# Second-layer edge weights as fp32 products on two row tiles of 64, and a double-buffered one-hot

### Which function is being tuned?

```python
h = jnp.maximum(_layernorm(x), 0.0)
...
h_s = s @ lin1_ws * a / sqrt(64);  h_v = einsum('nci,cd->ndi', v, lin1_wv) * a / sqrt(32)
hid = silu(edge_scalars @ fc_w1 / sqrt(64))        # (E, 64)
w = hid @ fc_w2 / sqrt(64)                         # (E, 224): w1 64, w2 64, w3 32, w4 32, w5 32
es = h_s[edge_src];  ev = h_v[edge_src];  e0, e1 = edge_attr[:, :1], edge_attr[:, 1:4]
m_s1 = w1 * es * e0;  m_s2 = w4 * (ev . e1) / sqrt(3)
m_v1 = (w2 * es) e1;  m_v2 = w3 * ev * e0;  m_v3 = w5 * cross(ev, e1) / sqrt(2)
agg_s, agg_v = segment_sum(concat(m_s...), dst), segment_sum(concat(m_v...), dst)
...
y = x + gated(sc(h) + linear2(agg_s, agg_v))
```

### Which lines change?

The weights are computed in one fp32 product per tile with 64 rows of contraction, where before each tile had two fp32r products of 128 rows (high and low parts of the hidden values against two parts of `fc2`). Two tiles of a pair use the upper and the lower 64 rows of TensorE; `BLOCKS` pairs them so that the tiles of a pair lie in different PSUM banks, and the host orders the edge scalars accordingly. The split of `fc2`, two of the three Silu calls and both subtractions are gone. The one-hots get a second buffer, so that they wait for the readers of two steps before. The cut diff leaves out semaphore declarations only.

```diff
@@ -63,6 +62,11 @@
+BLOCKS = ((2, 4), (0, 5), (1, 3))
...
@@ -87,7 +91,7 @@
         k = dict(
             ident=sb("ident", [P, P]), iota=sb("iota", [P, SLOTS]),
             wv=sb("wv", [P, 4, OUTS]), ws=sb("ws", [P, 2, OUTS]),
-            fc1=sb("fc1", [P, P]), fc2=sb("fc2", [P, 2, WNUM], F32R),
+            fc1=sb("fc1", [P, P]), fc2=sb("fc2", [P, WNUM]),
             l1s=sb("l1s", [P, P]), l1v=sb("l1v", [VEC, VEC]),
             scs=sb("scs", [P, 2, OUTS]), scv=sb("scv", [VEC, OUTS]),
             a=sb("a", [P, NODE_TILES]),
...
@@ -151,7 +154,7 @@
             wv, ws = k["wv"], k["ws"]
             to = [
                 (k["fc1"][0:64, 0:64], fc_w1), (k["fc1"][64:128, 64:128], fc_w1),
-                (fc2_in[0:64, :], fc_w2), (fc2_in[64:128, :], fc_w2),
+                (k["fc2"][0:64, :], fc_w2), (k["fc2"][64:128, :], fc_w2),
                 (k["l1s"][0:P:2, 0:64], lin1_ws), (k["l1s"][1:P:2, 64:128], lin1_ws),
                 (k["scs"][0:P:2, 0, :], sc_ws), (k["scs"][1:P:2, 1, :], sc_ws),
                 (ws[32:64, 0, :], lin2_ws[64:96, :]), (ws[64:96, 0, :], lin2_ws[64:96, :]),
...
@@ -245,10 +248,6 @@
             for c, row, i, sign in CROSS:
                 w = wv[row:row + NV, c, NV * i:NV * i + NV]
                 dve.tensor_scalar_mul(w, w, sign / math.sqrt(2.0))
-
-            dve.tensor_copy(k["fc2"][:, 0, :], fc2_in[:, :]).then_inc(s_chain, 1)
-            dve.wait_ge(s_chain, 8 + 2 * nch)
-            dve.tensor_sub(k["fc2"][:, 1, :], fc2_in[:, :], k["fc2"][:, 0, :].bitcast(F32))
 
         @block.tensor
         def _(pe):
...
@@ -514,8 +513,8 @@
         idx=sb("idx", [P, RING, STEP_TILES], I32),
         rows=sb("gathered", [P, RING, STEP_TILES, FEAT]),
         est=sb("edge_stream", [P, RING, EST_COLS]),
-        hid2=sb("hidden_parts", [P, 2, 2, PAIRS * P], F32R),
-        hot=sb("onehot", [P, STEP_TILES, SLOTS]),
+        hid=sb("hidden", [P, 2, PAIRS * P]),
+        hot=sb("onehot", [P, 2, STEP_TILES, SLOTS]),
         s=sb("weighted_onehot", [P, 2, STEP_TILES, 4, SLOTS]),
         msg=sb("messages", [P, 2, STEP_TILES, MSG]),
         sums=sb("sums", [P, 2, SUMS]),
...
@@ -625,11 +622,7 @@
                 u = n % 2
                 scale = 1.0 / math.sqrt(64.0)
                 ps = b["hid_ps"][:, 0:PAIRS * P]
-                act.activation(b["hid2"][0:64, u, 0, :], ps[0:64, :], ACT.Silu, scale=scale)
-                act.activation(b["hid2"][64:128, u, 1, :], ps[64:128, :], ACT.Silu, scale=scale)\
-                   .then_inc(b["high_ok"], 1)
-                act.wait_ge(b["high_ok"], step + 1)
-                act.activation(ps, ps, ACT.Silu, scale=scale).then_inc(b["hid_ok"], 1)
+                act.activation(b["hid"][:, u, :], ps, ACT.Silu, scale=scale).then_inc(b["hid_ok"], 1)
 
             def copy_sums(half, i, n):
                 step = RING * i + n
...
@@ -658,7 +651,7 @@
                     for c in range(4):
                         at = PAIRS * P + 4 * t + c
                         last = act.activation(
-                            b["s"][:, n % 2, t, c, :], b["hot"][:, t, :], ACT.Copy,
+                            b["s"][:, n % 2, t, c, :], b["hot"][:, n % 2, t, :], ACT.Copy,
                             scale=b["est"][:, n % RING, at:at + 1])
                 last.then_inc(b["s_act_ok"], 1)
 
...
@@ -681,14 +674,15 @@
         @block.vector
         def _(dve):
 
-
             def onehots(i, n):
                 step = RING * i + n
                 if n >= 1:
-                    dve.wait_ge(b["s_ok"], 2 * step)
-                    dve.wait_ge(b["s_act_ok"], step)
+                    dve.wait_ge(b["hid_ok"], step + 1)
+                if n >= 2:
+                    dve.wait_ge(b["s_ok"], 2 * step - 2)
+                    dve.wait_ge(b["s_act_ok"], step - 1)
                 dve.tensor_tensor(
-                    b["hot"][:, :, :],
+                    b["hot"][:, n % 2, :, :],
                     b["hid_ps"][:, IOTA_AT:IOTA_AT + SLOTS].unsqueeze(1).broadcast_to([P, STEP_TILES, SLOTS]),
                     k["rel"][:, bass.ds(step * STEP_TILES, STEP_TILES)].unsqueeze(2)
                     .broadcast_to([P, STEP_TILES, SLOTS]), ALU.is_equal).then_inc(b["hot_ok"], 1)
...
@@ -708,7 +702,7 @@
                 dve.tensor_tensor(
                     b["s"][:, n % 2, 2 * p:2 * p + 2, :, :],
                     ea[:, 2 * p:2 * p + 2, :].unsqueeze(3).broadcast_to([P, 2, 4, SLOTS]),
-                    b["hot"][:, 2 * p:2 * p + 2, :].unsqueeze(2).broadcast_to([P, 2, 4, SLOTS]), ALU.mult)\
+                    b["hot"][:, n % 2, 2 * p:2 * p + 2, :].unsqueeze(2).broadcast_to([P, 2, 4, SLOTS]), ALU.mult)\
                     .then_inc(b["s_ok"], 1)
 
             def messages(i, n, left):
...
@@ -740,15 +734,6 @@
                 vectors(slice(U_FY, U_FZ + 1, 3), W_F, slice(1, 3))
                 vectors(slice(U_FX, U_FX + 1), W_F, slice(0, 1)).then_inc(b["msg_ok"], 1)
 
-            def split(i, n, t):
-                step = RING * i + n
-                if t == 0:
-                    dve.wait_ge(b["hid_ok"], step + 1)
-                u = n % 2
-                first, second = ((slice(0, 64), slice(64, 128)), (slice(64, 128), slice(0, 64)))[t]
-                dve.tensor_sub(b["hid2"][second, u, t, :], b["hid_ps"][first, 0:PAIRS * P],
-                               b["hid2"][first, u, t, :].bitcast(F32)).then_inc(b["split_ok"], 1)
-
             def add(half, base):
                 a = k["acc"][:, :, bass.ds(base, SLOTS)]
                 out = b["out_ps"][0:OUTS, 0:2 * P].rearrange("p (a n) -> p a n", a=2)
...
@@ -772,9 +757,6 @@
                     weigh(i, n + 1, 1)
                 if n >= 1:
                     at = bases(2 * step - 2, 2)
-                if left >= 2:
-                    split(i, n + 2, 0)
-                    split(i, n + 2, 1)
                 if n >= 1:
                     if n >= 2:
                         dve.wait_ge(b["out_mm"], step - 1)
...
@@ -814,22 +793,26 @@
                 pe.wait_ge(b["est_in"][n % RING], 16 * (i + n // RING + 1))
                 pe.wait_ge(b["hot_ok"], step if n >= 1 else 1)
                 if n >= 1:
-                    pe.wait_ge(b["split_ok"], 2 * step)
+                    pe.wait_ge(b["hid_ok"], step)
                 pe.matmul(b["hid_ps"][:, 0:PAIRS * P], k["fc1"][:, :], b["est"][:, n % RING, 0:PAIRS * P],
                           start=True, stop=True).then_inc(b["hid_mm"], 1)
 
             def weights(i, n):
                 step = RING * i + n
-                pe.wait_ge(b["split_ok"], 2 * step + 2)
+                pe.wait_ge(b["hid_ok"], step + 1)
                 pe.wait_ge(b["s_ok"], 2 * step + 2)
                 if n >= 1:
                     pe.wait_ge(b["msg_ok"], step)
-                for t in range(STEP_TILES):
-                    p, half = divmod(t, 2)
-                    for part in range(2):
+                for p, tiles in enumerate(BLOCKS):
+                    for half, t in enumerate(tiles):
+                        r = slice(64 * half, 64 * half + 64)
+                        if t == 3:
+                            pe.wait_ge(b["w_first"], step + 1)
                         last = pe.matmul(b["w_ps"][:, t * BANK // 2:t * BANK // 2 + WNUM],
-                                         b["hid2"][:, n % 2, half, p * P:(p + 1) * P], k["fc2"][:, part, :],
-                                         start=part == 0, stop=part == 1)
+                                         b["hid"][r, n % 2, p * P:(p + 1) * P], k["fc2"][r, :],
+                                         start=True, stop=True)
+                        if t == 2:
+                            last.then_inc(b["w_first"], 1)
                 last.then_inc(b["w_mm"], 1)
 
             def sum_tile(n, t):
...
@@ -1052,8 +1035,9 @@
     attr[:NODES] = np.asarray(node_vec1)[:, 0]
     more = TILES * P - EDGES
     tiled = lambda v: np.ascontiguousarray(v.reshape(TILES, P).T)
-    scalars = np.zeros((STEPS, PAIRS, 2, P, NS), np.float32)
+    scalars = np.zeros((STEPS, STEP_TILES, P, NS), np.float32)
     scalars.reshape(-1, NS)[:EDGES] = np.asarray(edge_attr_64)
+    scalars = scalars[:, np.array(BLOCKS)]
     ea = np.pad(np.asarray(edge_attr_4), ((0, more), (0, 0)))
     stream = np.empty((STEPS, P, EST_COLS), np.float32)
     stream[:, :, :PAIRS * P] = scalars.transpose(0, 2, 4, 1, 3).reshape(STEPS, P, PAIRS * P)
```

More of the change, by code:

```diff
@@ L8 @@
 I32 = mybir.dt.int32
-F32R = mybir.dt.float32r
 ALU = mybir.AluOpType
@@ L128, in setup @@
         ones = sb("ones", [P, P])
-        fc2_in = sb("fc2_in", [P, WNUM])
         turned = [ctx.enter_context(nc.psum_tensor(f"turned{n}", [P, nch, P], F32)) for n in range(2)]
@@ L528, in edge_buffers @@
         zeroed=sem("linear2_zeroed"), iota_ok=sem("iota_in_ps"), ea_ok=sem("edge_attributes_in_ps"),
-        high_ok=sem("high_parts_ready"),
         hid_mm=sem("hidden_product_done"), hid_ok=sem("hidden_ready"),
-        split_ok=sem("hidden_split"),
-        w_mm=sem("weights_done"),
```

(8 more changed lines are left out.)

### Where does the old version spend its time?

The page is one execution under the profiler, slowest core; times in us unless marked ns, Lnnn a source line. Parts: engine busy times, 40 slices in busy tenths (PEclk is TensorE's granted clock), DMA queues, the critical chain, the costliest instruction groups (busy, mean ns, idle before and its releaser), DMA issues. The chain is left out here.

```text
span 2248.5 us, 64476 instructions
## 1 busy us (share of the span) xinstructions
PE 2145.8 (95%) x21698; PEld 1912.1 (85%) x21698; DVE 1810.9 (81%) x4202; ACT 1481.3 (66%) x4190; POOL 1535.3 (68%) x1622
## 2 busy tenths in 40 slices
PE   5969999999999999999999999999999999999997
PEld 4758888888888888888888888888888888888885
DVE  5748888888888888888888888888888888888877
ACT  3846666666666666666666666666666666666655
POOL 0257777777777777777777777777777777777726
PEclk9979999999999999999999999999999999999995
DMA  3533333333333333333333333333333333333319
GB/s 114 178 89 93 92 95 92 89 90 90 92 89 90 89 92 90 89 89 89 94 89 89 90 89 93 89 89 90 89 92 90 89 89 91 91 90 89 90 39 288
DMA packets 156092, 217.31 MB, mean 97 GB/s; under 512 B 32640, under 2 KB 128832, under 8 KB 156048
## 3 DMA queue, kind: packets, MB, share of 16 engines
q0 software_dynamic: 77392, 136.17, 22.3%
q1 hardware_dynamic: 78368, 79.81, 12.6%
q10 hardware_dynamic: 288, 0.85, 0.1%
HBM read 200.65 MB, written 16.06 MB: 96 GB/s over the span
## 5 line engine op out<-in xcount | busy, mean ns | idle before, releaser
L583 POOL DMA_INDIRECT gathered<-h_table,src_sb x1563 | 1477.6, 945 | 548.1 <-issue 405.8
L732 DVE TENSOR_TENSOR messages<-weights_ps,gathered 128x576 f32<-128x576 f32 (+2 forms) x1044 | 558.1, 595 | 0.0
L660 ACT ACTIVATE weighted_onehot<-onehot,edge_stream 128x64 f32<-128x64 f32 x2088 | 525.2, 336 | 1.6
L848 PE MATMUL sums_ps_a<-messages,weighted_onehot 128*64 128x160 f32 x6264 | 484.7, 304 | 0.0
L848 PE MATMUL sums_ps_b<-messages,weighted_onehot 128*64 128x160 f32 x6264 | 469.9, 299 | 0.0
L830 PE MATMUL weights_ps<-fc,hidden_parts 128*128 128x224 f32 x3132 | 413.2, 282 | 49.7 <-issue 43.8
L830 PEld LDWEIGHTS weights_ps<-fc,hidden_parts 128*128 128x128 f32 x3132 | 372.1, 193 | 77.7 <-issue 77.6
L848 PEld LDWEIGHTS sums_ps_a<-messages,weighted_onehot 128*64 128x64 f32 x6264 | 407.3, 137 | 30.1 <-issue 0.4
L848 PEld LDWEIGHTS sums_ps_b<-messages,weighted_onehot 128*64 128x64 f32 x6264 | 427.7, 137 | 0.1
L690 DVE TENSOR_TENSOR onehot<-hidden_ps,rel 128x384 f32<-128x384 f32 x261 | 145.4, 557 | 290.5 <-ACT weighted_onehot L660 284.1
L708 DVE TENSOR_TENSOR weighted_onehot<-weights_ps,onehot 128x512 f32<-128x512 f32 x522 | 332.8, 677 | 2.1 <-PE sums_ps_b L848 2.0
(11 more groups left out here) (96 smaller groups left out, 1545.9 us busy)
## 6 DMA issues: line engine op xcount, KB each, us to landing
edge_stream<-in_edge_stream SPq DMA_DIRECT2D x261, 204.0 KB
gathered<-h_table,src_sb POOLq DMA_INDIRECT x1563
xin<-in_x SPq DMA_DIRECT2D x24, 320.0 KB, 3.5
h_table<-rows POOLq DMA_DIRECT2D x24, 320.0 KB, 4.5
x_again<-in_x SPq DMA_DIRECT2D x24, 320.0 KB, 4.6
y<-out_rows SPq DMA_DIRECT2D x24, 320.0 KB, 4.0
dst_i<-in_dst SPq DMA_DIRECT2D x1, 783.0 KB, 6.7
src_sb<-in_src ACTq DMA_DIRECT2D x1, 783.0 KB, 6.7
```

Of the source, the lines that this page charges most:

```text
L583: pool.indirect_dma_start(b["rows"][:, slot, t, :], None, table[:, :], bass.IndirectOffsetOnAxis(ap=of, axis=0)).then_inc(b["rows_in"][slo ...
L660: last = act.activation(b["s"][:, n % 2, t, c, :], b["hot"][:, t, :], ACT.Copy, scale=b["est"][:, n % RING, at:at + 1])
L732: return dve.tensor_tensor(m[:, :, units, :], w[:, :, of:of + NV].unsqueeze(2).broadcast_to([P, STEP_TILES, count, NV]), ev[:, :, comps, : ...
L848: last = pe.matmul(out, lhs, rhs, start=start, stop=stop, skip_group_check=True)
```

### How fast was the old version?

| what | value |
|---|---|
| time, median of 3 runs (range) | 2249.05 us (2246.24 to 2249.28) |
| profiled execution: time, span | 2250.51 us, 2248.5 us |
| mean granted TensorE clock | 0.981 |
| busy, share of the span: PE, PEld | 2145.8 us (95%), 1912.1 us (85%) |
| busy: DVE, ACT, POOL | 1810.9 us (81%), 1481.3 us (66%), 1535.3 us (68%) |
| subtractions for the low part, L749 DVE | 290.0 us busy in 522, 556 ns each |
| one-hots, L690 DVE | 145.4 us busy in 261; idle before them 290.5 us, ended by ACT's L660 in 284.1 us |
| messages on DVE, L732 alone | 558.1 us busy in 1044 |
| one step's three Silu calls at 1006.38 us, ACT | 0.48, 0.48 and 0.47 us |

### What happened to the run time?

Faster: a run takes 3.6% less time than it did.

| | before | after |
|---|---|---|
| time, median (range) | 2249.16 us (2246.24 to 2249.39) | 2167.59 us (2167.23 to 2169.1) |
| profiled execution: span | 2248.5 us | 2165.8 us |
| mean granted TensorE clock | 0.981 | 0.982 |
| last weights burst begins | 2176.82 us | 2094.95 us |
| last gather begins | 2155.39 us | 2091.80 us |

A weights burst is the group of twelve matmul records that a step's six weight products leave in the trace. The ratio is 0.9641, with a 95% interval of 0.9625 to 0.9658: 3.6% faster. Nearly the whole gain lies in front of the last weights burst (81.9 us by the traces).

A forecast was written before the change was run, and what follows sets the result against it. The prediction took GpSimd's gathers to bound the edge pass after the change, at about 7.52 us a step, with TensorE close. From 2249 us it took 68 us for steps and 3 us at the end: 2178 us, range 2162 to 2225.

The forecast's parts named there:

- The one-hot's single buffer delays VectorE and so the weights: Edge pass, late steps: one-hots wait 0.99 us for ScalarE to release their only buffer, delaying messages and the next weights.
- The subtractions and Silu calls gone also help to take VectorE off the path: Edge pass: dropping both subtractions, about 1.1 us of VectorE a step, and two of three Silu calls helps free VectorE.
- TensorE's 7.50 us shrinks because row tiles overlap: Weight products in the edge pass: 12 overlapping fp32 passes of 224 columns take 1.3 us a step against 1.58.
- Gathers alone set the new pace, 7.52 us: GpSimd in the edge pass: six gathers of 1.25 us limit the step, which falls from 7.78 to about 7.52 us.
- 68 us from the steps and 3 us at the end: Edge pass: 0.26 us over 261 steps saves 68 us; GpSimd no longer running a ring ahead saves 3 us more.
- If row tiles did not overlap, 2510 us: Rival for the weight products: 239 ns a pass, 2.87 us a step against 1.58, steps of 8.8 us; slower had chance 0.10.

### Why was the prediction right in its outcome, and where its steps missed?

**The main cause of the gain is the second one-hot buffer.** Alone in the kernel before it gave 2173.9 us (ratio 0.9664), with all of the fp32r work still there; the whole change gives 2167.6 us (0.9641). The row tiles and the shorter chain of Silu and subtractions, alone with one buffer, gave only 2220.2 us (0.9875). The forecast was 2178 us, 10 us above the measured time. Below, a weights burst is the group of a step's six weight products on TensorE.

- *The one-hot's single buffer delays VectorE and so the weights.* Right, and the traces show more: the buffer closed a loop of two steps. TensorE's second turn of a step, ScalarE's copy and its eight weighted one-hots, then one-hots, messages and weighted one-hots on VectorE led to the weights burst after the next: 15.67 or 15.51 us for two steps, against 15.0 us of TensorE's own work. That is why a short step of 7.50 us took turns with a long one of 8.17 or 8.01 us. The prediction knew only the 8.17 us and put the mean step at 7.84 us; it was 7.80 us. With the second buffer alone added, every step from the fourth burst on takes 7.51 us.
- *The subtractions and Silu calls gone also help to take VectorE off the path.* They did not have to go: with only the buffer added, steps are 7.51 us. With only the row tiles, VectorE's wait for ScalarE grew from 284 to 610 us, time it would have spent subtracting. In the whole change the row tiles and the shorter chain are worth about 6 us, nearly all of it at the start of the edge pass: by the fourth weights burst the whole change is 6.5 us ahead of the buffer alone. About 3.8 us of that come between the first gather and the first burst, where every kernel with row tiles was quicker; the rest comes while the granted clock differs, and its cause stays open.
- *TensorE's 7.50 us shrinks because row tiles overlap.* The overlap was right and the step failed. The burst fell from 1.50 to 1.34 us, near the 1.3 us forecast, but the way from the turn before it to the burst grew from 0.25 to 0.42 us: the trace shows 0.17 us without a weight load between the 128-row turn and the 64-row products, a term that the prediction did not have. TensorE's step stayed at 7.51 us. That this did not spoil the forecast was luck: the gathers would have held the step at about the same length anyway. The Trainium skill, TensorEngine Tiling (Array Packing), Tiling Modes, Key Properties, states that changing the tiling mode drains TensorE; the gap lies where the mode changes, so the trace agrees, but no run here takes the change of mode away alone.
- *Gathers alone set the new pace, 7.52 us.* The number was right and "alone" wrong. With 0.22 us a step less work for TensorE the time stayed at 2169.9 us; with a sixth of the gathers left out it stayed at 2166.8 us; with both it fell to 2118.5 us, in steps of 7.29 us. GpSimd at 7.50 to 7.52 us and TensorE at 7.51 us are tied.
- *68 us from the steps and 3 us at the end.* The 3 us are the term that was mis-sized. The last gather came 63.6 us earlier (2155.39 to 2091.80 us), near the 68; from the first gather to the last, six of them took 7.76 us before, not 7.78, and 7.52 us after. But from the last gather to the last weights burst it was 21.4 us before and 3.2 us after: 18 us less, not 3, because GpSimd ran about three steps ahead in its ring of four while it waited for slots, and after the change it is only just in time. 63.6 + 18.3 = 81.9 us, against a measured gain of 81.6. The same 81.9 us counted on TensorE are 8.3 us up to the fourth weights burst and 73.6 us from there on, where the step fell from 7.80 to 7.51 us.
- *If row tiles did not overlap, 2510 us.* No run has row tiles without overlap. With the upper tile's three products put before the lower tile's, the two still overlapped, 0.49 us late, and the kernel took 2296 us, 2.0% slower than before. The price was too high: it took 239 ns for a pass from the modelled busy time of a 384-column pass. By starts such a pass takes 0.32 us, which makes 0.19 us for 224 columns, and within one row tile the passes did start 0.19 us apart. By estimate from that, a burst without any overlap is about 2.3 us and not 2.87 us.

### What carries over to other kernels?

When long and short steps take turns, look for a loop that closes over two steps: follow the late start back through the engines until it reaches the same engine two steps earlier, and give the single buffer in it a second one, before making any engine's work shorter. Price the new limit from the next engine's row, and compare it with the one behind it: here TensorE and GpSimd were within about 0.01 us a step, so that cutting either one alone did not shorten the kernel. And where a producer runs a ring ahead and becomes the limit, and you count by its work, add the ring's lead, here 18 us, as gain at the end.

### What did the runs show of the hardware?

- Products on the two row tiles of 64 overlap: with neighbours alternating between the tiles, the 12 fp32 records of 224 columns start in pairs less than 0.01 us apart, after the first a pair every 0.19 us. With three products of one tile issued before the three of the other, each tile still has a start every 0.19 us, and by the starts the second tile begins 0.49 us behind the first, ahead of passes issued before it. The burst takes 1.34 and 1.82 us.
- Going from whole-array products to the row tiles cost 0.17 us without a weight load. Between the row tiles and the column tiles of the sums there were 0.28 us without one, where from whole-array products to the same sums it was 0.11 us. From the turn to the sums TensorE took 1.76 us with and without row tiles: the gaps ate all that the faster passes gave.
- A gather of 128 rows took 0.945 us of GpSimd with VectorE 81% busy and 0.948 us with 73%, and about 0.30 us until the next, 1.25 us in both.
